# Causal masking moved from VectorE and GpSimd to TensorE in a decoder's self attention

### What is the reference?

```python
def _L1_attn_ref(x, wq_w, wq_b, wk_w, wk_b, wv_w, wv_b, wo_w, wo_b):
    ...
    q = (x @ wq_w + wq_b).reshape(b, l, NH, HD)
    k = (x @ wk_w + wk_b).reshape(b, l, NH, HD)
    v = (x @ wv_w + wv_b).reshape(b, l, NH, HD)
    ...
    scores = jnp.einsum('bnqh,bnkh->bnqk', q, k) / scale
    causal = jnp.tril(jnp.ones((l, l), bool))
    scores = jnp.where(causal, scores, jnp.finfo(scores.dtype).min)
    attn = jax.nn.softmax(scores, axis=-1)
    ctx = jnp.einsum('bnqk,bnkh->bnqh', attn, v)
    ctx = ctx.transpose(0, 2, 1, 3).reshape(b, l, D)
    return ctx @ wo_w + wo_b
```

### What was edited?

Two triangle masks are put among the constants, converted to bf16 with the identity, and copied by four small DMAs into `cbx`, so that each 64-row half of TensorE's array has both 64-row halves of the identity and of the masks. `hide` adds a 128 x 128 mask to the scores in PSUM with four matmuls for a pair of heads (identity times mask, two halves of depth 64 each). It is called once for each pair of units and once for each pair of heads and key tile in the second pass. Units go out in pairs (`GRAIN = 2`): TensorE waits for both banks, and signals once after the masks. VectorE takes a plain `tensor_reduce` into `part` and then one more reduction per group; GpSimd's triangles are gone.

```diff
@@ l0_attn, scalar
-                act.activation(env.cb[:, :], env.cf[:, 0:P], ACT.Copy)
+                act.activation(env.cb[:, :], env.cf[:, 0:3 * P], ACT.Copy)
@@ l0_xattn, sync
+                for tile in range(2):
+                    for half in range(2):
+                        sp.dma_start(env.cbx[tile * ROW_TILE:(tile + 1) * ROW_TILE, half, :],
+                                     env.cb[half * ROW_TILE:(half + 1) * ROW_TILE, :]).then_inc(s_cbx, 16)
...
+                sp.wait_ge(s_cbx, 16 * 4)
@@ heads_loop
+    GRAIN = 2 if causal else 1
...
-        return min(U, U * (point + 1) // POINTS + 1)
+        return min(U, (U * (point + 1) // POINTS + 1) // GRAIN * GRAIN)
...
-        mx = sb(name + "_mx", [P, 2, COLS], F32)
+        mx = sb(name + "_mx", [P, COLS], F32)
...
-                def triangle(g, kt):
-
-                    pool.wait_ge(s_exp, g * PAIRS + (kt + 1) * (G // 2))
-                    square = Pr[:, kt, :, 0:P]
-                    pool.affine_select(square, square, [[0, G], [1, P]], ALU.is_ge, 0.0, base=0,
-                                       channel_multiplier=-1).then_inc(s_tri, 1)
-
...
+                def hide(out, mask):
+
+                    for half in range(2):
+                        for j in range(2):
+                            tile = base(j)
+                            last = pe.matmul(out(j), env.cbx[tile:tile + ROW_TILE, half, 0:P],
+                                             env.cbx[tile:tile + ROW_TILE, half, mask:mask + P],
+                                             start=False, stop=(half == 1), tile_position=(tile, 0))
+                    return last
+
...
-                    bank_free(g, at(n))
-                    h, qt, e = units[n]
-                    k0, k1 = keys_of(qt, e)
-                    tile, to = base(h), place(h, 0)
-                    pe.matmul(slot(n)[:, 0:k1 - k0], hb.q(u)[tile:tile + HALF, to, qt * P:(qt + 1) * P],
-                              hb.k(u)[tile:tile + HALF, to, k0:k1], start=True, stop=True,
-                              tile_position=(tile, 0)).then_inc(s_1, 1)
+                    for m in range(n, n + GRAIN):
+                        bank_free(g, at(m))
+                    for m in range(n, n + GRAIN):
+                        h, qt, e = units[m]
+                        k0, k1 = keys_of(qt, e)
+                        tile, to = base(h), place(h, 0)
+                        last = pe.matmul(slot(m)[:, 0:k1 - k0], hb.q(u)[tile:tile + HALF, to, qt * P:(qt + 1) * P],
+                                         hb.k(u)[tile:tile + HALF, to, k0:k1], start=True, stop=not causal,
+                                         tile_position=(tile, 0))
+                    if causal:
+                        last = hide(lambda j: slot(n + j)[:, k1 - P:k1], P)
+                    last.then_inc(s_1, GRAIN)
...
-                                             stop=(half == 1), tile_position=(tile, 0))
+                                             stop=(half == 1 and not causal), tile_position=(tile, 0))
+                    if causal:
+                        last = hide(lambda j: out(j)[:, 0:P], 2 * P)
                     last.then_inc(s_2, 1)
...
-                    if part == 0 and causal:
-                        pe.wait_ge(s_tri, g * KT + (kt + 1))
-                    elif part == 0:
+                    if part == 0:
                         pe.wait_ge(s_exp, g * PAIRS + (kt + 1) * (G // 2))
...
-                        dve.wait_ge(s_1, g * U + (n + 1))
+                        dve.wait_ge(s_1, g * U + (n // GRAIN * GRAIN + GRAIN))
...
-                        if causal:
-                            dve.tensor_tensor_reduce(slot(n)[:, 0:k1], slot(n)[:, 0:k1], env.later[:, L - k1:L], 1.0, -3e38,
-                                                     ALU.add, ALU.max, mx[:, g % 2, col:col + 1]).then_inc(s_1free, 1)
-                        else:
-                            dve.tensor_reduce(part[:, col, e:e + 1], slot(n)[:, 0:k1 - k0], AX, ALU.max).then_inc(s_1free, 1)
+                        dve.tensor_reduce(part[:, col, e:e + 1], slot(n)[:, 0:k1 - k0], AX, ALU.max).then_inc(s_1free, 1)
                     dve.wait_ge(s_1free, g * U + U)
-                    if not causal:
-                        dve.tensor_reduce(mx[:, g % 2, :], part[:, :, :], AX, ALU.max).then_inc(s_step, 1)
-                        dve.wait_ge(s_step, g * 2 + 1)
-
-                    by = mx[:, g % 2, :].rearrange("p (o c) -> p o c", o=2)
+                    dve.tensor_reduce(mx[:, :], part[:, :, :], AX, ALU.max).then_inc(s_step, 1)
+                    dve.wait_ge(s_step, g * 2 + 1)
+
+                    by = mx[:, :].rearrange("p (o c) -> p o c", o=2)
@@ constants
+    hide = np.where(i[:, None] >= i[None, :], 0.0, -1e30).astype(np.float32)
+    put(hide)
+    put(hide.T)
```

More of the change, by code:

```diff
@@ L739, in l0_xattn @@
         s_c = [sem(f"c0_ctx{b}") for b in range(B)]
+        s_cbx = sem("cbx")
         s_qps = sem("c0_qps")
@@ L1622, in heads_loop @@
             hb.grow(env, c, name, R)
-        if causal:
-            s_tri = sem(name + "_tri")
         s_ones = sem(name + "_ones")
@@ L1697, in _ @@
                     load_v(g, g)
-                if not causal:
[L1699 to L1706, removed]
+                for g in range(GROUPS - R):
+                    reload_v(g, g % R)
             @block.tensor
             def _(pe):
+                def hide(out, mask):
[6 more added lines that the diff above has]
+                    return last
                 def bank_free(g, k):
@@ L1805, in group @@
                                 unit(g + a, (u + a) % R, m, first + (u + a) // R)
-                                done += 1
+                                done += GRAIN
                             if point == M_POINT and ahead:
                                 maxima(g + 1)
-                for n in range(U):
+                for n in range(0, U, GRAIN):
                     unit(0, 0, n, 0)
-                for n in range(max(LEAD, FIRST)):
+                for n in range(0, max(LEAD, FIRST), GRAIN):
                     if n == FIRST:
@@ L1859, in maxima @@
                 def maxima(g):
-                    if g >= 2:
-                        dve.wait_ge(s_mh, g - 1)
                     for n in range(U):
-                        dve.wait_ge(s_1, g * U + (n + 1))
+                        dve.wait_ge(s_1, g * U + (n // GRAIN * GRAIN + GRAIN))
                         h, qt, e = units[n]
@@ L1866, in maxima @@
                         col = h % 2 * COLS // 2 + h // 2 * TB + qt
-                        if causal:
-                            dve.tensor_tensor_reduce(slot(n)[:, 0:k1], slot(n)[:, 0:k1], env.later[:, L - k1:L], 1.0, -3e38,
-                                                     ALU.add, ALU.max, mx[:, g % 2, col:col + 1]).then_inc(s_1free, 1)
-                        else:
-                            dve.tensor_reduce(part[:, col, e:e + 1], slot(n)[:, 0:k1 - k0], AX, ALU.max).then_inc(s_1free, 1)
+                        dve.tensor_reduce(part[:, col, e:e + 1], slot(n)[:, 0:k1 - k0], AX, ALU.max).then_inc(s_1free, 1)
                     dve.wait_ge(s_1free, g * U + U)
-                    if not causal:
-                        dve.tensor_reduce(mx[:, g % 2, :], part[:, :, :], AX, ALU.max).then_inc(s_step, 1)
-                        dve.wait_ge(s_step, g * 2 + 1)
-                    by = mx[:, g % 2, :].rearrange("p (o c) -> p o c", o=2)
+                    dve.tensor_reduce(mx[:, :], part[:, :, :], AX, ALU.max).then_inc(s_step, 1)
+                    dve.wait_ge(s_step, g * 2 + 1)
+                    by = mx[:, :].rearrange("p (o c) -> p o c", o=2)
                     dve.tensor_scalar(mh[:, :, 0, :], by, -1.0, None, ALU.mult).then_inc(s_step, 1)
-                    dve.wait_ge(s_step, g + 1 if causal else g * 2 + 2)
+                    dve.wait_ge(s_step, g * 2 + 2)
                     dve.scalar_tensor_tensor(mh[:, :, 1, :], by, -1.0, mh[:, :, 0, :], ALU.mult, ALU.subtract).then_inc(s_mh, 1)
@@ L2144, in _ @@
                 sp.wait_ge(s_out, 16 * CHUNKS)
-CF = 3 * P + 2 * E + ETILES + 4 * L
-CF_FIRST = 3 * P + 2 * E + ETILES
+CF = 5 * P + 2 * E + ETILES + 3 * L
+CF_FIRST = 5 * P + 2 * E + ETILES
 MATS = {
@@ L2215, in build @@
         env.cf = sb("cf_sb", [P, CF], F32)
-        env.cb = sb("cb_sb", [P, P], BF16)
+        env.cb = sb("cb_sb", [P, 3 * P], BF16)
+        env.cbx = sb("cbx_sb", [P, 2, 3 * P], BF16)
         mh = sb("mhalf", [P, TB], F32)
@@ L2220, in build @@
         parts = []
-        for n in (P, P, P, E, E, ETILES, L, L, L, L):
+        for n in (P, P, P, P, P, E, E, ETILES, L, L, L):
             parts.append(env.cf[:, at:at + n])
             at += n
-        env.ident, env.tri, env.ones, env.iota16, env.thr16, env.iota32, env.cos, env.sin, env.sin_neg, env.later = parts
-        env.identb = env.cb[:, :]
```

(3 more changed lines are left out.)

### What does the profiler show before the change?

One profiled execution on the slowest core, in us unless ns is written; L12 is line 12 of the kernel. 1 busy time (PEld: TensorE's weight loads), 2 busy tenths in 40 slices (PEclk: granted clock), 3 DMA queues, 4 the chain that ended last, 5 costly groups with the idle time before them and its releaser, 6 DMA issues. The chain is left out here.

```text
span 1739.7 us, 28918 instructions
## 1 busy us (share of the span) xinstructions
PE 1512.4 (87%) x11090; PEld 803.9 (46%) x11090; DVE 1115.0 (64%) x2526; ACT 780.2 (45%) x1028; POOL 370.6 (21%) x439
## 2 busy tenths in 40 slices
PE   6776599996999978919998879999999999999976
PEld 3454357873499976503334512333333333333365
DVE  4778515554122216937874677889988988986266
ACT  2333214431111111315657403777777777778622
POOL 3655410003110006732333410000000000000151
PEclk9987689997999998958998956999999999999999
DMA  9534420003499951683421640223322233220001
GB/s 339 171 116 134 137 55 1 1 1 109 154 313 336 334 194 49 225 269 86 119 81 33 175 135 1 58 61 93 76 58 58 58 86 86 58 58 1 2 1 49
DMA packets 149773, 190.10 MB, mean 109 GB/s; under 512 B 15467, under 2 KB 123775, under 8 KB 149522
## 3 DMA queue, kind: packets, MB, share of 16 engines
q1 hardware_dynamic: 136716, 154.97, 29.6%
q0 software_dynamic: 9200, 29.64, 5.5%
q10 hardware_dynamic: 3734, 3.83, 0.7%
HBM read 129.78 MB, written 58.34 MB: 108 GB/s over the span
## 5 line engine op out<-in xcount | busy, mean ns | idle before, releaser
L1871 DVE TENSOR_REDUCE xa_part<-psum 128x1 f32<-128x401 f32 (+1 forms) x1024 | 515.7, 567 | 67.5 <-PE psum L1733 67.3
L1842 ACT ACTIVATE xa_P<-psum 128x1024 f32<-128x1024 f32 (+1 forms) x416 | 425.6, 1023 | 158.3 <-PE psum L1757 154.4
L1733 PE MATMUL psum<-xa_K,sa_Q 48*128 48x401 bf16 (+1 forms) x1024 | 317.5, 353 | 16.1 <-PEq L1911 8.8
L1757 PE MATMUL psum<-sa_Q,xa_K 50*128 50x512 bf16 (+3 forms) x1664 | 305.9, 383 | 2.8 <-DMA sa_Q<-xa_mrow 2.8
L1774 PE MATMUL psum<-xa_P,xa_V 128*32 128x256 f32 (+1 forms) x3328 | 267.4, 393 | 4.1 <-issue 2.9
L1733 PEld LDWEIGHTS psum<-xa_K,sa_Q 48*128 48x128 bf16 x1024 | 90.4, 95 | 229.7 <-DVE xa_part L1871 202.6
L1868 DVE CUSTOM_DVE_ANT_0 psum<-psum,cf_sb 128x128 f32<-128x128 f32 (+3 forms) x256 | 118.2, 521 | 47.5 <-PE psum L1733 47.3
L1774 PEld LDWEIGHTS psum<-xa_P,xa_V 128*32 128x32 f32 (+1 forms) x3328 | 66.3, 108 | 160.4 <-issue 90.9
L1676 POOL DMA_DIRECT2D xa_V<-vx x16 | 16.7, 1044 | 510.7 <-PE psum L1774 505.1
L1247 PE MATMUL psum<-xtT,wgu 128*128 128x128 f32 x992 | 115.9, 275 | 1.6 <-ACT xtT L1283 1.6
L1247 PEld LDWEIGHTS psum<-xtT,wgu 128*128 128x128 f32 x992 | 115.5, 192 | 3.5 <-issue 1.0
(11 more groups left out here) (221 smaller groups left out, 2214.6 us busy)
## 6 DMA issues: line engine op xcount, KB each, us to landing
wgu<-in_f_gu SPq DMA_DIRECT2D x31, 1024.0 KB, 7.4
xa_K<-kx SPq DMA_DIRECT2D x192, 100.1 KB, 5.3
wdn<-in_f_dn SPq DMA_DIRECT2D x31, 512.0 KB, 7.7
vx<-xv_v SPq DMA_DIRECT2D x48, 256.0 KB, 3.2
xa_V<-vx POOLq DMA_DIRECT2D x16, 768.0 KB
sa_Q<-qs SPq DMA_DIRECT2D x64, 96.0 KB, 2.2
sa_K<-ks SPq DMA_DIRECT2D x64, 96.0 KB, 2.2
sa_Q<-qx SPq DMA_DIRECT2D x64, 96.0 KB, 2.2
```

The source lines that it names most:

```text
L1733: pe.matmul(slot(n)[:, 0:k1 - k0], hb.q(u)[tile:tile + HALF, to, qt * P:(qt + 1) * P], hb.k(u)[tile:tile + HALF, to, k0:k1], start=True, s ...
L1757: last = pe.matmul(out(j), hb.k(u)[tile:tile + depth, to, kt * P:kt * P + r], hb.q(u)[tile:tile + depth, to, q0(kt):L], start=(half == 0), ...
L1842: act.activation(Pr[0:r, (u * KT + kt) % PR, h:h + 2, 0:w_], S_PS(p)[0:r, :, 0:w_], ACT.Exp, scale=SCALE).then_inc(s_exp, 1)
L1871: dve.tensor_reduce(part[:, col, e:e + 1], slot(n)[:, 0:k1 - k0], AX, ALU.max).then_inc(s_1free, 1)
```

### What were the times without the change?

| what | value |
|---|---|
| time, median of 3 runs | 1742.22 us (1741.47 to 1753.89) |
| the profiled execution, its own time | 1741.47 us |
| span of the profiled execution | 1739.7 us |
| busy: TensorE matmul / VectorE / ScalarE / GpSimd | 1512.4 / 1115.0 / 780.2 / 370.6 us |
| causal loop, first to last VectorE maximum | 771.4 to 924.3 us |
| causal loop, second pass of scores | 786.4 to 937.6 us |
| VectorE maxima of the causal loop (L1868) | 118.2 us busy, 256 of 521 ns |
| GpSimd triangles (L1689) | 40.5 us busy, 64 of 633 ns |
| maxima of the context loop (L1871) | 515.7 us busy |

### Did it help?

Slower: a run takes 1.3% more time than it did.

| | before | after |
|---|---|---|
| time, median | 1742.84 us, 4 runs | 1767.33 us (1764.88 to 1769.25), 4 runs |
| ratio | | 1.0128, 95% interval 1.0107 to 1.0149 |
| span of the profiled execution | 1739.7 us | 1761.3 us |
| first causal unit | 771.15 us | 772.65 us |
| first score matmul of the second pass | 786.41 us | 793.73 us |

A forecast was written before the change was run, and what follows sets the result against it. The TensorE-VectorE bank hand-over was taken to bound the causal loop: eight pairs at 9.6 us plus about 1 us give 10.6 us per group against 9.32 us, +20 us over 16 groups, 1762 us; range 1743 to 1784 us.

The forecast's parts named there:

- What bounds the stretch: Causal loop, about 155 us: the bank hand-over between TensorE and VectorE sets the pace; dropping GpSimd's triangles gives almost nothing.
- VectorE's gain: VectorE, causal loop: plain instead of masked reductions, less one added reduction, save 0.4 us per group at most.
- The masks on TensorE: TensorE's queue, causal loop: 64 more matmuls per group, 16 sets, 4.2 us of the 4.7 us it waited.
- strongest way to the other side: Causal loop: masks fit wholly into TensorE's waits, hand-over hidden; only VectorE's 0.4 us per group counts, 6 us faster, 1736 us.
- The length of the hand-over: First-pass pairs: bank free to next reduction 0.75 us, plus a 0.45 us reduction: 1.2 us per pair, 9.6 us for eight.
- What stands in the way: TensorE's queue, causal loop: closing steps and second-pass work in its way add about 1 us more per group.
- The sum: Causal loop: 10.6 us per group against 9.32 us, +20 us over 16 groups.
- The context loop: The loop after the causal loop: claimed unchanged.

### Why was the prediction right on the time, and which terms were off?

The forecast was 1762 us, with a range of 1743 to 1784 us and 0.60 for slower by over 1%. The measured time was 1767.33 us, 1.3% slower. The main cause of the loss is that the units of the first pass go out in pairs with only three PSUM banks between TensorE and VectorE. With the pairing undone and all masks kept, the kernel took 1749.13 us, 0.3% above the kernel before; with the pairing alone added to the kernel before, it took 1766.41 us. At full clock the period of a group of heads was 9.32 us before, 9.67 us with the masks alone (in place of VectorE's masking and GpSimd's triangles), 10.17 us with the pairing alone and 10.86 us with both; so 0.34 us of the 1.54 us between the first and the last appears only with both together, and the 1766.41 us of the pairing alone contain 11.5 us of groups lengthened, mostly at a lower clock, against 5.8 us in the kernel before. From the first causal unit to the context loop the profiled executions took 240.4 us before, 239.9 us with the masks alone, 260.4 us with the pairing alone and 260.5 us with both.

- **What bounds the stretch.** The forecast said that the hand-over of banks sets the pace of the causal loop, and that GpSimd's triangles lie beside it. Right. GpSimd's busy time fell from 3.24 to 0.75 us per group and VectorE's from 7.91 to 7.47 us, while the group grew from 9.32 to 10.86 us; VectorE's idle time grew from 1.41 to 3.39 us. With the triangles put back on GpSimd the period was 10.63 us, shorter and not longer.
- **VectorE's gain.** It was put at 0.4 us per group at most, and 0.44 us of busy time was measured. Right, to a few hundredths.
- **The masks on TensorE.** The forecast put the sixteen sets at 4.2 us of TensorE's queue per group, nearly all of its slack. Somewhat too high as a queue cost: with single units all masks together took about 2.6 us per group of the time that TensorE's weight loads waited (4.9 us before, 2.3 us then) and lengthened the group by 0.35 us. That they go mostly into TensorE's waits, which the forecast kept for its strongest way to the other side, holds with single units. But within the pairs they were not free: leaving out the unit masks brought 10.86 us down to 10.07 us, and giving the other half back to GpSimd 0.23 us.
- **The length of the hand-over.** This is a term that was mis-sized. The forecast took a pair to cost VectorE one reduction of 0.45 us plus the hand-over from a free bank to the next reduction. The hand-over was estimated at 0.75 us for a pair; from the first weight load to the first maximum 0.50 and 0.54 us were measured, against 0.42 us for a single unit.
- **What stands in the way.** This term was mis-sized the other way: 1 us per group was allowed for the closing steps and the second pass. With the 0.52 us of those two pairs, all eight pairs come to an estimate of 7.8 us, which leaves 3.1 us of the 10.86 us for this term. VectorE ran dry for 0.85 us behind a single product with V, and did so at more than one product. Single units with masks took 9.67 us; putting the same units in the queue by twos made it 10.31 us, and tying banks and signal together 10.86 us. So 0.64 us of the pairing's 1.19 us is the place in the queue (two together, the first held back for the second), and 0.55 us the tie; in the tie, the two banks and the joint signal each keep most of the loss alone (10.83 us with own signals, 10.57 us with own banks).
- **The sum.** Forecast 10.6 us per group, measured 10.86 us; the two wrong terms, 1.8 us too much and 2.1 us too little, mostly cancelled, which is luck. Forecast +20 us, measured +21.6 us between the two spans. That sum hides two things that the forecast did not have: the first 32 units, which run at a granted clock of 0.50 and with nothing else for TensorE to do, took 5.8 us longer, more than two groups' share of 1.3 us each; and the kernel before lost 5.8 us in five longer groups, the three longest at a lower clock, where the changed kernel lost 1.7 us.
- **The context loop.** It was forecast unchanged, and it is: from its first unit to the end both kernels take 728.2 us.

Why the changed kernel keeps TensorE's full granted clock (1.00) after 800 us and the kernel before does not is not settled. The kernel before with pairing alone had a clock of 0.50 until 826 us, and the changed kernel without the unit masks 0.51 from 796 to 808 us. All seven kernels with mask matmuls, in either pass and in pairs or single, had 1.00 from 812 us on at the latest and kept it through the loop; the two without them are the ones that dipped or came up late. No run varied TensorE's activity by itself, so this is a pattern and not a shown cause.

### What carries over to other kernels?

When two engines pass a few buffers back and forth, count the work that the consumer still has when the producer is let in again, and compare it with the longest block that stands in the producer's queue between two visits. Over three buffers the consumer has two units left when the producer is let in for one, and one unit left when it is let in for a pair; behind a product of 1.06 us that was not enough. Moving work off the consumer then buys nothing: here VectorE had 0.44 us less to do per group and waited 1.98 us more. If work has to move to the producer, move it with the old granularity first; undoing the pairing alone brought 1767 us down to 1749 us, though not below the 1743 us without the move.

### What did the hardware show that was not expected?

- A set of 64-row mask matmuls costs little beside other work: with single units TensorE took 64 more matmuls of 128 columns per group in 0.35 us more, with matmuls busy in all of the 9.67 us, and its weight loads still waited 2.3 us of them for VectorE.
- A masked maximum is two instructions on VectorE, the custom operation and a read of its accumulator of 0.14 us (127 of them took 17.8 us from 803 to 877 us of the kernel before); 512 keys took 0.72 us before the read, and a plain reduction of 512 keys 0.69 us in all.
- The granted clock came out differently for the same arithmetic in another order: with pairing alone the mean clock of a run was between 0.907 and 0.911, beside 0.913 to 0.922 for the kernel before, and in the profiled run five groups took 11.40 to 13.89 us instead of 10.17 us. A kernel's regular period and its time can thus point to different causes.
